# Local attention on four 64x64 TensorE tiles per pixel position, with half of the score sums on TensorE

### What does this kernel compute?

```
x = features.reshape(b, c, h, 4, w, 4)                      # b 64, c 64, h 16, w 16
reduce_feats = x.mean((3, 5)).reshape(b, c, hw).transpose(0, 2, 1)
unf = x.transpose(0, 1, 2, 4, 3, 5).reshape(b, c, hw, n).transpose(0, 2, 3, 1)   # hw 256, n 16
q  = _ln(reduce_feats, ln_q_w, ln_q_b) @ Wq.T               # 8 heads of 8 channels
kv = _ln(unf, ln_kv_w, ln_kv_b) @ Wkv.T
attn = softmax(einsum('bhpd,bhpnd->bhpn', q * scale, k), axis=-1)
aggre = einsum('bhpn,bhpnd->bhpd', attn, v)
return reduce_feats + aggre @ proj_w.T + proj_b
```

### Which lines change?

Each 128x128x128 product with a block-diagonal matrix becomes four products of 64x64x64: two images (rows of the array) by two halves of the patches (columns). The products of one image go to a bank of their own, in blocks of 8 pixels, and the loops `together` alternate instructions of two images. The scores of the first image are still summed by VectorE; those of the second are summed by eight accumulating TensorE products with the identity (its key and query channels are permuted for that), and VectorE scales them out of PSUM. The inverse root takes ten single steps (two rounds of Newton's form, the second one of higher order, with a factor 0.375 folded into the weights), spread between other VectorE work. The orders of all four engines are new.

```
+ROOT_FACTOR = 0.375
...
-        kq = t.sb("kq", [P, 16, P])
+        kq = [t.sb(f"kq{i}", [P, 16, 64]) for i in range(2)]
...
-        k_bank = [t.ps(f"k_bank{i}", [P, 4, P]) for i in range(2)]
-        v_bank = t.ps("v_bank", [P, 4, P])
-        x_bank = [t.ps(f"x_bank{i}", [P, 4, 2, 64]) for i in range(2)]
+        k_bank = [t.ps(f"k_bank{i}", [P, 8, 64]) for i in range(2)]
+        v_bank = t.ps("v_bank", [P, 8, 64])
+        x_bank = [t.ps(f"x_bank{i}", [P, 8, 64]) for i in range(2)]
...
+                def tiles(bank, slot, half, n, img, weights):
+                    block = slice(64 * img, 64 * img + 64)
+                    for side in range(2):
+                        last = pe.matmul(bank[64 * side:64 * side + 64, n % 8], patches(slot, half, n, img, side),
+                                         weights[block, block], start=True, stop=True)
+                    return last
+                def keys(u, slot, half, img, part):
+                    wait(pe, kq_done[img], 2 * u + part)
+                    for n in range(8 * part, 8 * part + 8):
+                        last = tiles(k_bank[img], slot, half, n, img, k.w_k)
+                        if n == 8 * part + 7:
+                            last.then_inc(k_mm[img], 1)
+                        yield
...
+                def together(first, second):
+                    for _ in zip_longest(first, second):
+                        pass
+                def sum_second(u):
+                    pe.wait_ge(kq_done[1], 2 * u + 2)
+                    wait(pe, h_ready, u - 1)
+                    for d in range(8):
+                        last = pe.matmul(second_logit, k.ident[:], kq[1][:].rearrange("p n (d h) -> p n d h", d=8)[:, :, d],
+                                         start=(d == 0), stop=(d == 7))
+                    last.then_inc(second_summed, 1)
...
+                        if unit_in(u - 1):
+                            sum_second(u - 1)
+                        together(keys(u, slot, half, 0, 0), centred(far, ahead, other, 1, 0))
+                        together(values(u - 1, prev, other, 0, 0, 0), keys(u, slot, half, 1, 0))
+                        together(centred(far, ahead, other, 0, 0), values(u - 1, prev, other, 1, 0, 1))
+                        together(keys(u, slot, half, 0, 1), centred(far, ahead, other, 1, 1))
+                        together(values(u - 1, prev, other, 0, 1, 2), keys(u, slot, half, 1, 1))
...
+                        together(centred(far, ahead, other, 0, 1), values(u - 1, prev, other, 1, 1, 3))
...
-                def sum_scores(u, part):
-                    dve.wait_ge(kq_done, 4 * u + 2 * part + 2)
-                    dve.tensor_reduce(logit[:, P * part:P * part + P],
-                                      kq[:, 8 * part:8 * part + 8].rearrange("p n (h d) -> p (n h) d", d=8), AX, ALU.add).then_inc(logits_raw, 1)
+                def sum_first(u):
+                    dve.wait_ge(kq_done[0], 2 * u + 2)
+                    wait(dve, denom_ready, u)
+                    wait(dve, weight_ready, u)
+                    dve.tensor_reduce(logit_of(0), kq[0][:].rearrange("p n (h d) -> p n h d", d=8), AX, ALU.add).then_inc(logits_raw, 1)
+                def scale_second(u, slot, half):
+                    dve.wait_ge(second_summed, u + 1)
+                    dve.tensor_tensor(logit_of(1), second_logit, scales(slot, half, 1), ALU.mult).then_inc(second_scaled, 1)
```

More of the change, by code:

```diff
@@ L10 @@
 from contextlib import ExitStack
+from itertools import zip_longest
 import numpy as np
@@ L267, in local_attention @@
         text_rstd, text_shift = t.sb("text_rstd", [P, 64]), t.sb("text_shift", [P, 64])
-        text_var, text_root, text_half = (kq[:, i, 0:64] for i in range(3))
+        second_logit = a_bank[:, 256:384].rearrange("p (n h) -> p n h", h=8)
+        text_var, text_root, text_half = (kq[0][:, i, 0:64] for i in range(3))
         affine_loaded, text_stored, text_measured = t.sem("affine_loaded"), t.sem("text_stored"), t.sem("text_measured")
@@ L297, in unit_in, with patches @@
             return 0 <= u < 2 * PAIRS
-        def patches(slot, half, i, j):
-            return pixel[slot][:, i, j // 2, half, :, j % 2]
+        def patches(slot, half, n, img, side):
+            i, j = n // 4, n % 4
+            return pixel[slot][64 * img:64 * img + 64, i, j // 2, half, 64 * side:64 * side + 64, j % 2]
         def at(slot, lag):
@@ L383, in body @@
                         u, lag, nxt = 2 * r + half, 1 + half, at(slot, 1)
+                        if pair_in(r + lag):
+                            features(r + lag, at(slot, lag), 1 - half)
                         if unit_in(u - 2):
                             sum_pixels(u - 2, half)
-                            normalise(u - 2, half)
-                        if pair_in(r + lag):
-                            features(r + lag, at(slot, lag), 1 - half)
                         if half and pair_in(r - 2):
                             weigh_text(r - 2)
+                        if unit_in(u - 2):
+                            normalise(u - 2, half)
                         if half and r == PAIRS:
@@ L410, in reorder, with square_pixels @@
                     last.then_inc(reordered, 1)
[L412 to L416, removed]
+                def square_pixels(r, slot, half, img, part):
+                    act.wait_ge(x_turned[img], 4 * r + 2 * half + part + 1)
+                    if part == 0 and half == 0:
                         wait(act, rooting, ROOTING * (r - 2) + 1)
[L418 to L423, removed]
+                    for n in range(8):
+                        group = 16 * half + 8 * part + n
+                        last = act.activation(x_bank[img][:, n], x_bank[img][:, n], ACT.Square,
+                                              accum_out=squares[slot % 2][:, group, img:img + 1])
+                    last.then_inc(summed_squares[img], 1)
                 def patch_means(r, slot):
@@ L442, in move_queries @@
                 def move_queries(r, slot):
-                    wait(act, kq_done, 8 * (r - 2) + 8)
+                    for img in range(2):
+                        wait(act, kq_done[img], 4 * (r - 2) + 4)
                     act.wait_ge(q_mm, r + 1)
@@ L464, in body @@
                         u, lag, nxt = 2 * r + half, 1 + half, at(slot, 1)
[L465 to L468, removed]
+                        ahead = at(slot, lag)
                         if half and pair_in(r + 1):
@@ L471, in body @@
                         if pair_in(r + 2):
+                            reorder(r + 2, at(slot, 2), half, 0)
                             reorder(r + 2, at(slot, 2), half, 1)
-                        if pair_in(r + lag):
-                            square_pixels(r + lag, at(slot, lag), 1 - half, 0)
+                        if unit_in(u - 1):
+                            exponential(u - 1)
                         if pair_in(r + 2):
@@ L477, in body @@
                         if pair_in(r + lag):
-                            square_pixels(r + lag, at(slot, lag), 1 - half, 1)
-                        if unit_in(u - 2):
-                            turned(u - 2)
+                            square_pixels(r + lag, ahead, 1 - half, 1, 0)
                         if pair_in(r + 2):
@@ L483, in body @@
                         if pair_in(r + lag):
-                            square_pixels(r + lag, at(slot, lag), 1 - half, 2)
+                            square_pixels(r + lag, ahead, 1 - half, 0, 0)
+                        if pair_in(r - 1):
+                            normalise_text(r - 1, half)
+                        if unit_in(u - 2):
+                            turned(u - 2)
                         if half and pair_in(r + 1):
@@ new lines, in centred @@
+                def centred(r, slot, half, img, part):
+                    if not pair_in(r):
+                        return
+                    pe.wait_ge(reordered, 8 * r + 4 * half + 2 * part + 2)
+                    wait(pe, summed_squares[img], 4 * r + 2 * half + part)
+                    for n in range(8 * part, 8 * part + 8):
+                        last = tiles(x_bank[img], slot, half, n, img, k.centre)
+                        if n == 8 * part + 7:
+                            last.then_inc(x_turned[img], 1)
+                        yield
@@ new lines, in keys, with values @@
+                def keys(u, slot, half, img, part):
+                    if not unit_in(u):
+                        return
+                    wait(pe, kq_done[img], 2 * u + part)
+                    for n in range(8 * part, 8 * part + 8):
+                        last = tiles(k_bank[img], slot, half, n, img, k.w_k)
+                        if n == 8 * part + 7:
+                            last.then_inc(k_mm[img], 1)
+                        yield
+                def values(u, slot, half, img, part, order):
+                    if not unit_in(u):
+                        return
```

(147 more changed lines are left out.)

93 lines of the change are left out of this document (34 added, 59 removed).

### Where does the old version spend its time?

How to read it: one execution, slowest core, us unless ns; L and a number is a source line. 1 busy time by engine, 2 the same in 40 slices (tenths; PEclk the granted TensorE clock), 3 DMA queues, 4 the chain that set the end, 5 groups by cost and what they waited for, 6 DMA issues and landing times. The chain is left out here.

```text
span 1496.4 us, 42013 instructions
## 1 busy us (share of the span) xinstructions
PE 1411.2 (94%) x14511; PEld 1308.6 (87%) x14511; DVE 1157.2 (77%) x2532; ACT 1087.9 (73%) x5823; POOL 804.5 (54%) x767
## 2 busy tenths in 40 slices
PE   5899999999999999999999768889899999969998
PEld 4899999999999999999999658889799999955665
DVE  3889999999999999999999848564567777773554
ACT  6888888888888888888887154554567677754554
POOL 4387878787888888787878415220810100112221
PEclk7999999999999999999999979999999999988999
DMA  7322222222222222222220040040200000002444
GB/s 224 139 86 86 86 86 86 86 85 81 77 81 79 85 84 86 86 86 85 86 96 1 1 113 2 3 171 4 57 30 2 30 30 30 30 30 64 94 90 90
DMA packets 83909, 106.57 MB, mean 71 GB/s; under 512 B 70467, under 2 KB 73539, under 8 KB 74563
## 3 DMA queue, kind: packets, MB, share of 16 engines
q1 hardware_dynamic: 83426, 101.99, 21.9%
q10 hardware_dynamic: 288, 2.10, 0.4%
HBM read 87.30 MB, written 18.87 MB: 71 GB/s over the span
## 5 line engine op out<-in xcount | busy, mean ns | idle before, releaser
L421 ACT ACTIVATE x_bank<-x_bank 128x64 f32<-128x64 f32 x2048 | 431.5, 279 | 37.8 <-PE x_bank L502 37.7
L421 ACT ACTIVATION_READ_ACCUMULATOR x_bank<-x_bank 128x1 f32 x2048 | 404.5, 230 | 0.0
L359 POOL TENSOR_TENSOR wv<-wv 128x1024 f32<-128x1024 f32 (+2 forms) x192 | 279.7, 1457 | 147.8 <-DVE wv L671 137.8
L502 PE MATMUL x_bank<-centre,pixel 128*128 128x128 f32 x2048 | 292.2, 288 | 15.7 <-ACT x_bank L421 8.2
L537 PE MATMUL v_bank<-w_v,pixel 128*128 128x128 f32 x2048 | 294.8, 287 | 7.3 <-DVE wv L671 7.2
L502 PEld LDWEIGHTS x_bank<-centre,pixel 128*128 128x128 f32 x2048 | 269.7, 202 | 17.3 <-issue 16.5
L530 PE MATMUL k_bank<-w_k,pixel 128*128 128x128 f32 x2048 | 273.3, 282 | 3.8 <-DVE kq L634 3.8
L537 PEld LDWEIGHTS v_bank<-w_v,pixel 128*128 128x128 f32 x2048 | 263.0, 198 | 13.4 <-DVE wv L671 8.9
L530 PEld LDWEIGHTS k_bank<-w_k,pixel 128*128 128x128 f32 x2048 | 256.8, 197 | 4.4 <-DVE kq L634 4.4
L671 DVE TENSOR_TENSOR wv<-v_bank,weight 128x512 f32<-128x512 f32 x256 | 174.4, 681 | 53.7 <-PE v_bank L537 50.8
L409 ACT ACTIVATE pixel<-x_half 128x256 f32<-128x256 f32 x512 | 208.3, 487 | 6.5 <-DMA x_half<-in_x 6.4
(11 more groups left out here) (192 smaller groups left out, 2443.9 us busy)
## 6 DMA issues: line engine op xcount, KB each, us to landing
x_half<-in_x SPq DMA_DIRECT2D x62, 1024.0 KB, 5.0
tokens_buffer<-h_scratch SPq DMA_DIRECT2D x1, 6144.0 KB, 18.2
h_scratch<-tokens_buffer SPq DMA_DIRECT2D x6, 1024.0 KB, 4.2
res<-h_scratch SPq DMA_DIRECT2D x32, 192.0 KB, 2.7
out<-final SPq DMA_DIRECT2D x32, 192.0 KB, 2.3
h_scratch<-tokens_buffer SPq DMA_DIRECT2D x2, 2048.0 KB, 16.3
x_half<-in_x ACTq DMA_DIRECT2D x2, 1024.0 KB, 6.3
h_scratch<-in_txt SPq DMA_DIRECT2D x1, 2048.0 KB, 10.3
```

What stands on the lines that cost most here:

```text
L359: pool.tensor_tensor(s[:, 0:m], s[:, 0:m], s[:, m:2 * m], ALU.add).then_inc(agg_part, 1)
L421: last = act.activation(bank[:, j, img], bank[:, j, img], ACT.Square, accum_out=squares[slot % 2][:, group, img:img + 1])
L502: last = pe.matmul(x_bank[i % 2][:, j].rearrange("p m c -> p (m c)"), patches(slot, half, i, j), k.centre[:], start=True, stop=True)
```

### How fast was the old version?

| | |
|---|---|
| median of 3 executions | 1503.77 us (1502.58 to 1504.85) |
| profiled execution: time, span | 1498.42 us, 1496.4 us |
| PE busy over the span | 1411.2 us (94%) |
| PE weight loads | 1308.6 us (87%) |
| DVE | 1157.2 us (77%) |
| ACT | 1087.9 us (73%) |
| POOL | 804.5 us (54%) |

### What was expected?

TensorE was taken to bound local attention at about 12.6 us per unit; afterwards ScalarE, fullest at 11.1 us, gives about 11.6 with bank handovers. 64 units times 1.0 us saves 64 us: 1440 us, between 1398 and 1492.

### What happened to the run time?

Slower: a run takes 3.9% more time than it did.

| kernel | median us (range) | ratio to the kernel before, 95% interval |
|---|---|---|
| before | 1503.17 (1497.95 to 1504.85) | |
| changed | 1562.22 (1551.70 to 1568.44) | 1.0392 [1.0325, 1.0459] |

The change makes the kernel 59 us slower. The profiled execution took 1568.44 us, with a span of 1566.1 us.

A forecast was written before the change was run, and what follows sets the result against it.

The forecast's parts named there:

- TensorE bounds the stage before the change: Local attention, 98 to 800 us: TensorE busy all 702 us at full clock, VectorE only 638.74, ScalarE 618.46, GpSimd 577.34.
- tiles of the two images overlap: TensorE's local products: alternating images use different array rows, so pairs come about 20 ns apart, 384 in some 7.7 us.
- The strongest way to a slower kernel: Tiles of the two images do not overlap: TensorE needs 15.5 us per unit, kernel about 1690 us; chance of slower 0.15.
- the identity sums add 1.9 us per unit: TensorE, local attention: 16 more pairs of load and multiply of at most 117 ns each, 1.9 us.
- ScalarE, as the fullest engine at 11.1 us per unit, then sets the pace at about 11.6: Local attention after the change: ScalarE keeps 11.1 us; with bank handovers a unit takes about 11.6 us, before 12.6.
- The sum: Whole kernel: 64 units times 1.0 us saved, 64 us less, with the stages behind unchanged.
- the inverse roots lose a step and most of their waits: VectorE, local attention: shorter roots, one 1218 ns sum less and a split scaling added leave about 10.4 us per unit.

### Why was the prediction wrong?

**The main cause.** The four small tiles quadruple TensorE's local products to 384 pairs of load and multiply per unit of work, and the kernel ran short of the instructions themselves. Between 98 and 850 us TensorE stood idle for 88 us with nothing missing that the profile shows ("issue"), and each of these gaps of 0.3 us or more, 71 of them, ended 1.18 to 1.61 us after a packet of its code had landed. With half as many products of twice the width, and the same banks, waits, orders and input loads, the kernel took 1468.84 us instead of 1562.22, and the gaps were gone. By estimate at most 31 of those 93 us can be the slightly faster wide tiles. The input loads make it worse: cut to 64 of 2048 columns, they gave back 50 us with the full number of products (1512.47 us), and none with half of it (1473.07 against 1468.84 us). In the changed kernel 256 instructions, one 16 KB packet of code, last 1.96 us at 15 ns a pair, and the packets started at least 3.2 us apart; in the kernel before the 256 lasted 15 us at 117 ns a pair. The Trainium skill, "Runtime: NRT & Kernel Launch", section "Instruction fetch mechanics", says that the code is refilled in blocks of 16 KiB, 256 instructions, by a DMA queue of the sequencer. The packets here agree: 261 of them, 4.28 MB, and 152 more than before the change for 38,912 more instructions of TensorE, 256 for each. The same section holds that this fetching is hidden because dispatch is slower than the fills; for TensorE in this kernel the 88 us of gaps, their ends behind the packets and the kernel with half the instructions say otherwise.

**That TensorE bounds the stage before the change: right.** It was busy for all of the 702 us between 98 and 800 us before the change, and fell to 555 us after it.

**That tiles of the two images overlap: right, and better than said.** 128 tile pairs took 1.96 us, 15 ns each; about 20 ns were forecast, and 33 ns was the pace of 128x64 tiles elsewhere in the kernel. The strongest way to a slower kernel named in the prediction, tiles that do not overlap, was the wrong one: the kernel became slower although they do.

**That the identity sums add 1.9 us per unit: right.** The 16 loads and multiplies span 1.95 us in the timeline.

**That ScalarE, as the fullest engine at 11.1 us per unit, then sets the pace at about 11.6: wrong, and this is the step that failed.** A unit takes 13.8 us. The busy times per unit came out as forecast: TensorE 10.9 us (10.7 forecast), VectorE 10.6 (10.4), ScalarE 11.0 (11.1). What failed is the step from them to the pace. The sum compared busy times and took instructions to be there when an engine is free. The supply of code was not a term of it, although it had the numbers: four times the local pairs, at a sixth of the spacing by its own forecast. Where the supply was relieved, by the wide products, the unit came to 12.05 us and the kernel to 32 us under the one before; the forecast was 64. But that kernel also had up to 31 us from its faster tiles. So without the shortage the change would have gained between nothing and 32 us: at least half of the forecast gain would still have been missing, and whether the direction would have held is not shown.

**That the inverse roots lose a step and most of their waits: true of their count, not of their length.** They are ten instructions instead of twelve, and yet took 1.9 us of VectorE per unit instead of 1.4. The step (product - 10/3) x product reads both operands from SBUF and took 1756 ns for 68 elements, its neighbours 228. In the trace it starts while GpSimd runs an instruction and ends just behind it, here 0.55 us after its start:

```profile
421.20 1.92 DVE L659 SCALAR_TENSOR_TENSOR l_bank<-product 128x68 f32<-128x68 f32 x1
```

```profile
420.65 2.37 POOL L362 TENSOR_TENSOR f<-pixel 128x1024 f32<-128x1024 f32 x1
```

421.20 + 1.92 is 423.12 us, and 420.65 + 2.37 is 423.02. It is so in 31 of the 32 times: the step ended 91 to 99 ns after GpSimd's instruction. The one time that GpSimd was idle it took 236 ns. The Trainium skill, "GPSIMD Engine Reference", section "1. Specifications", says that GpSimd shares its SBUF interfaces with VectorE and that instructions of VectorE with two SBUF inputs contend for them. The trace agrees, and with one of the inputs in PSUM the step took 232 ns. Yet it is not why the kernel is slower: with this step split into two short ones alone it took 1564.91 us, against 1562.22. The time saved on VectorE turned into a longer wait for TensorE's values.

**What stays open.** With the DMA engines nearly idle TensorE still had 54 us of gaps. The packets of its code took 1.1 us each, but never started less than 3.2 us apart; what sets this distance, and how a load in progress delays the next start, is not shown. Why a kernel of 64x128 tiles, all else equal, ran at a mean granted clock of 0.64 is open too. In the kernel with wide products TensorE waited 55.8 us, 28 times, for the normalised query means that follow the slow root step; whether the short step would bring gain there was not tried. Nor was it shown how the rest of its 12.05 us per unit splits between that and the one value bank, for which TensorE waited 75.2 us.

### What carries over to other kernels?

Before a product is cut into more and smaller tiles, divide the time of the stage by its number of instructions: when the pairs of load and multiply go from 117 to 15 ns apart, count the supply of code as an engine of its own, and expect its gaps above all behind large loads, marked "issue" with no releaser. If the trace has the packets of the instruction queue, see whether the gaps end at a fixed distance behind them: here all 71 did. A test for it that needs no theory of the fetch is to halve the instructions at equal streamed columns, and to shrink the loads beside both versions: here the loads cost 50 us in one and nothing in the other. And a suspiciously long instruction is not yet a cause; shortening it from 1756 ns to two steps of about 230 ns moved nothing while another engine ran dry.

### What did the runs show of the hardware?

- 64x64 float32 tiles in all four quarters of the array, alternating between two images in different banks, followed each other 15 ns apart; 64x128 tiles of two images in different banks 59 ns apart at full clock and 105 ns at a granted clock of 0.50. Full 128x128 ones took 117 ns at full clock.
- TensorE's instructions came in 16 KB packets of 256 on a DMA queue of their own. A packet took 1.1 us, and packets started no less than 3.2 us apart. Large input loads delayed the starts (5.11 us apart in the mean, against 3.94) and cost 50 us in 1562.
- TensorE went on 1.18 to 1.61 us after such a packet had landed, in all of its 71 gaps without a releaser.
- A VectorE instruction with two SBUF operands ended only 91 to 99 ns after the GpSimd instruction that was running, 31 times of 31 (up to 1.99 us for 68 elements); with GpSimd idle it took 236 ns.
- After a gap of 1.8 us in TensorE's work the granted clock fell from full (2.4 GHz) to 0.50 (1.2 GHz).
